# Output gates computed in the projection phase and loaded in the recurrence

### Which function is being tuned?

```python
xn = _layernorm(x)
q, k, v = [silu(causal_conv(einsum('btd,cd->bct', xn, W))) for W in (Wq, Wk, Wv)]   # C = 1024 channels
k = k / norm(k)
def step(S, xs):                       # over the tokens, per batch and head
    kt, vt, qt, at, bt = xs
    v_old = einsum('bhij,bhj->bhi', S, kt)
    upd = vt - at[..., None] * v_old
    S = clip(at * S + bt * upd[..., :, None] * kt[..., None, :], -5.0, 5.0)
    return S, einsum('bhij,bhj->bhi', S, qt)
y = scan(step, S0, ...)
g = silu(einsum('btd,cd->btc', xn, Wg) + bg)
out = x + einsum('btc,dc->btd', y * g, Wo) + moe(xn)
```

### What does the change do?

Gates of one block of 128 channels for one sequence are computed in 32 of the projection steps, 4 to 19 and 77 to 92: one half of 512 tokens before the step's own matmuls and one behind them, both in PSUM bank 6, with a Silu on ScalarE for each at the start and the end of its part of the step. The results go to a new tensor in device memory (16.8 MB in 64 stores). In the recurrence the matmuls and Silus of the gates are gone; two more loads per pair of chunks bring the gates with the residual rows, which are now loaded one slot earlier. GpSimd multiplies by the gate before `old_state` in every slot.

```diff
+    gate_steps = ([u for u in range(GATES_AT + 3, FIRST)] + [u for u in range(FIRST + E * PACE + 1, ALL)])[:HP * B]
+    FIRST_GATES = FIRST - GATES_AT - 3
...
+        gate_out = [t[:].rearrange("p n h -> p (n h)") for t in (dx, softplus)]
...
+        def gate_part(u):
+            return gate_steps.index(u) if u in gate_steps else None
...
+            def store_gate(n, half):
+                hp, b = divmod(n, B)
+                sp.wait_ge(gated_ready, 2 * n + half + 1)
+                sp.dma_start(dram["gate"][hp * P:(hp + 1) * P, b * T + half * 512:b * T + (half + 1) * 512],
+                             gate_out[n % 2][:, half * 512:(half + 1) * 512]).then_inc(gated_out[n % 2], 16)
...
+                n = gate_part(u + 2)
+                if n is not None:
+                    store_gate(n, 0)
                 sp.wait_ge(qkv_ready, u + 1)
                 sp.dma_start(dram["qkv"][a, hp * P:(hp + 1) * P, b * T:(b + 1) * T], act_out[:, u % NBUF, :]).then_inc(stored[u % NBUF], 16)
+                if n is not None:
+                    store_gate(n, 1)
...
+            def gate_half(n, half):
+                hp, b = divmod(n, B)
+                if n == 0 and half == 0:
+                    pe.wait_ge(wgo_in, 48)
+                    pe.wait_ge(cum_used, 2)
+                elif n == FIRST_GATES and half == 0:
+                    pe.wait_ge(oe_ready, E)
+                    pe.wait_ge(gated_ready, 2 * n)
+                else:
+                    pe.wait_ge(gated_ready, 2 * n + half)
+                mm(ps[6][:], wg[:, hp * P:(hp + 1) * P], xT[:, b * T + half * 512:b * T + (half + 1) * 512],
+                   start=True, stop=True).then_inc(gated_ps, 1)
...
+                n = gate_part(u)
+                if n is not None:
+                    gate_half(n, 0)
...
+                if n is not None:
+                    gate_half(n, 1)
...
+            def gate_half(n, half):
+                hp = n // B
+                act.wait_ge(gated_ps, 2 * n + half + 1)
+                if n == 0 and half == 0:
+                    act.wait_ge(wgo_in, 48)
+                    act.wait_ge(logs_ready, 2)
+                if n >= 2 and half == 0:
+                    act.wait_ge(gated_out[n % 2], n // 2 * 32)
+                nc.scalar.activation(gate_out[n % 2][:, half * 512:(half + 1) * 512], ps[6][:], ACT.Silu,
+                                     bias=bg[:, hp:hp + 1]).then_inc(gated_ready, 1)
...
             for u in range(ALL + 2):
+                n = gate_part(u)
+                if n is not None:
+                    gate_half(n, 0)
                 if u < ALL:
                     first_tap(u)
...
                     silu(u - 2)
                     if u - 2 in key_steps:
                         squares(key_steps.index(u - 2))
+                if n is not None:
+                    gate_half(n, 1)
...
-        gate = sb("gate", [P, HP, B, CK])
+        gate = sb("gate", [P, 2, 2, HP, CK])
...
+                    sp.dma_start(gate[:, j % 2, h, :, :], dram["gate"][:, tok(2 * j + h)].rearrange("(h p) t -> p h t", p=P)).then_inc(row_here[j % 2], 16)
...
-                if c % 2 == 0 and ok(c):
-                    load_rows(c // 2)
+                if c % 2 == 1 and ok(c + 1):
+                    load_rows((c + 1) // 2)
...
-                if f - LATE >= 1:
-                    pe.wait_ge(gate_ready, 4 * ((f - LATE - 2) // B + 1))
...
-            def gates(c, f):
-                t = tau(c)
-                pe.wait_ge(p_ready, min(f + 1, NCH))
-                pe.wait_ge(m_ready, min(f + 1, NCH))
-                for j in range(4):
-                    if j >= 2:
-                        pe.wait_ge(gate_ready, 4 * t + j - 1)
-                    for i in range(2):
-                        hp = 2 * j + i
-                        last = mm(ps[6 + j % 2][:, i * B * CK:(i + 1) * B * CK], wg[:, hp * P:(hp + 1) * P],
-                                  xT[:].rearrange("p (b t) -> p b t", b=B)[:, :, t * CK:(t + 1) * CK], start=True, stop=True)
-                    last.then_inc(gate_ps, 1)
...
-                if ok(c) and bat(c) == 1:
-                    gates(c, f)
...
-            def gates(c):
-                t = tau(c)
-                for j in range(4):
-                    act.wait_ge(gate_ps, 4 * t + j + 1)
-                    if j == 0 and t >= 1:
-                        act.wait_ge(yg_ready, B * t)
-                    for i in range(2):
-                        hp = 2 * j + i
-                        last = fn(gate[:, hp, :, :], ps[6 + j % 2][:, i * B * CK:(i + 1) * B * CK].rearrange("p (b t) -> p b t", b=B),
-                                  ACT.Silu, bias=bg[:, hp:hp + 1])
-                    last.then_inc(gate_ready, 1)
...
-                if ok(c) and bat(c) == 1:
-                    gates(c)
...
             def gated(c):
                 pool.wait_ge(yc_ready, c + 1)
-                pool.wait_ge(gate_ready, 4 * (tau(c) + 1))
+                j = c // 2
+                pool.wait_ge(row_here[j % 2], 64 * (j // 2 + 1))
                 if c >= 2:
                     pool.wait_ge(o_ps, (c - 2) // 2 + 1)
-                g.tensor_tensor(yg[:, c % 2, :, :], yc[:], gate[:, :, bat(c), :], ALU.mult).then_inc(yg_ready, 1)
+                g.tensor_tensor(yg[:, c % 2, :, :], yc[:], gate[:, j % 2, c % 2, :, :], ALU.mult).then_inc(yg_ready, 1)
...
-                if ok(c - 1) and bat(c - 1):
+                if ok(c - 1):
                     gated(c - 1)
                 if ok(c):
                     old_state(c)
                 if ok(z + 1):
                     values(z + 1)
-                if ok(c - 1) and bat(c - 1) == 0:
-                    gated(c - 1)
...
+        dram["gate"] = nc.dram_tensor("gate_scratch", (C, S), F32, kind="Internal").ap()
```

More of the change, by code:

```diff
@@ L94, in front @@
         rows_out = sb("rows_out", [P, 2, CT, D])
-        w_in, taps_in, moe_w_in = sems["w_in"], sems["taps_in"], sems["moe_w_in"]
+        w_in, taps_in, moe_w_in, wgo_in = [sems[n] for n in ("w_in", "taps_in", "moe_w_in", "wgo_in")]
         proj_ps, tap_ready, conv_chain, conv_ready = sem("proj_ps"), sem("tap_ready"), sem("conv_chain"), sem("conv_ready")
@@ L98, in front @@
         stored = [sem(f"stored{i}") for i in range(NBUF)]
-        pads, swap_ps, n2_ready, logs, scales = sem("pads"), sem("swap_ps"), sem("n2_ready"), sem("n2_logs"), sem("scales")
+        pads, swap_ps, n2_ready, logs = sem("pads"), sem("swap_ps"), sem("n2_ready"), sem("n2_logs")
         put_done, b1_ps, b1_ready = sem("put_done"), sem("b1_ps"), sem("b1_ready")
@@ L106, in front @@
         res_ready, res_out = sem("res_ready"), sem("res_out")
+        gated_ps, gated_ready, gated_out = sem("gated_ps"), sem("gated_ready"), [sem("gated_out%d" % i) for i in range(2)]
         raw = hidden[0:AROWS].rearrange("p a k t -> p (a k t)")[:, 0:S]
@@ L164, in front @@
         half_expert = next(e for e in range(E) if FIRST + e * PACE + 5 > norm_at[HALF_KEYS - 1])
+        wg, bg = big["wg"], big["bg"]
+        def gate_part(u):
+            return gate_steps.index(u) if u in gate_steps else None
         block = c2.enter_context(nc.Block())
@@ L206, in _ @@
             sp.wait_ge(res_out, 16 * NG)
+            for i in range(2):
+                sp.wait_ge(gated_out[i], HP * B // 2 * 32)
             sp.wait_ge(ab_out, 16 * 4)
@@ L338, in banks_free @@
                         pe.wait_ge(counted, 1)
+                        pe.wait_ge(gated_ready, 2 * FIRST_GATES)
                 elif part == 1:
@@ L491, in _ @@
             act.wait_ge(n2_ready, 3)
-            nc.scalar.activation(c_now[:], c_now[:], ACT.Exp).then_inc(scales, 1)
-            act.wait_ge(scales, 1)
+            nc.scalar.activation(c_now[:], c_now[:], ACT.Exp).then_inc(logs, 1)
+            act.wait_ge(logs, 3)
         @block.vector
@@ L743, in stream @@
         yc = sb("yc", [P, HP, CK])
-        gate = sb("gate", [P, HP, B, CK])
+        gate = sb("gate", [P, 2, 2, HP, CK])
         yg = sb("yg", [P, 2, HP, CK])
-        wg, wo, bg = big["wg"], big["wo"], big["bg"]
+        wo = big["wo"]
         row_in, row_out = sb("row_in", [P, 2, D]), sb("row_out", [P, 2, D])
@@ L759, in stream @@
          vt_ps, nvc_ready, nv_ready, rows_ready, inv_chain, back_ready, x11_ready, d1_ps, gt_ready, d2_ps, x12_ready,
-         z0_ps, r_ready, w_ps, w_ready, um_ready, s_ps, stg_ready, s_ready, y_ps, yc_ready, gate_ps, gate_ready, yg_ready,
+         z0_ps, r_ready, w_ps, w_ready, um_ready, s_ps, stg_ready, s_ready, y_ps, yc_ready, yg_ready,
          o_ps, o_ready) = [sem(n) for n in (
@@ L763, in stream @@
              "vt_ps nvc_ready nv_ready rows_ready inv_chain back_ready x11_ready d1_ps gt_ready d2_ps x12_ready "
-             "z0_ps r_ready w_ps w_ready um_ready s_ps stg_ready s_ready y_ps yc_ready gate_ps gate_ready yg_ready "
+             "z0_ps r_ready w_ps w_ready um_ready s_ps stg_ready s_ready y_ps yc_ready yg_ready "
              "o_ps o_ready").split()]
@@ L1304, in finish @@
```

(2 more changed lines are left out.)

### What does the profiler show before the change?

The page is one execution under the profiler, slowest core; times in us unless marked ns, Lnnn a source line. Parts: engine busy times, 40 slices in busy tenths (PEclk is TensorE's granted clock), DMA queues, the critical chain, the costliest instruction groups (busy, mean ns, idle before and its releaser), DMA issues.

```text
span 1475.6 us, 58230 instructions
## 1 busy us (share of the span) xinstructions
PE 1251.3 (85%) x25618; PEld 1037.5 (70%) x25618; DVE 1185.5 (80%) x1829; ACT 867.2 (59%) x1751; POOL 631.3 (43%) x632
## 2 busy tenths in 40 slices
PE   4774999988867277999999999999999999999881
PEld 2432665665534266889889889889889889888781
DVE  5898789888999569788788788778778788788715
ACT  3474667666755354666675666666665666664430
POOL 3376000000177253545555555555555555554320
PEclk9699899999997597999999999999999999999985
DMA  9263334333458642323323333333333333331100
GB/s 299 54 203 131 132 118 159 149 118 140 161 180 137 159 87 47 71 51 73 73 60 65 71 66 66 64 67 64 66 68 63 65 67 64 66 70 34 29 8 4
DMA packets 250785, 135.39 MB, mean 92 GB/s; under 512 B 213875, under 2 KB 231546, under 8 KB 250496
## 3 DMA queue, kind: packets, MB, share of 16 engines
q1 hardware_dynamic: 244576, 119.65, 30.2%
q0 software_dynamic: 5952, 11.97, 4.6%
HBM read 68.78 MB, written 64.49 MB: 90 GB/s over the span
## 4 chain that ended last, share of the span: by engine, by line
PE 52%; ACT 6%; DVE 5%; issue 3%; POOLq 0%; POOL 0%; ACTq 0%; DVEq 0%
PE PS L863 8%; PE PS L988 5%; PE PS L946 4%; PE PS L846 4%; PE PS L964 4%; PE PS L956 4%; PE PS L926 4%; PE PS L889 4%; PE PS L936 4%; PE PS L875 3%; PE PS L910 3%; PE PS L902 3%; PE PS L977 2%; ACT gam L1055 2%; DVE prod L1227 2%
## 5 line engine op out<-in xcount | busy, mean ns | idle before, releaser
L624 DVE SCALAR_TENSOR_TENSOR conv<-PS,taps,conv 128x1023 f32<-128x1023 f32 (+2 forms) x288 | 363.4, 1280 | 41.9 <-ACT conv L428 35.0
L377 PE MATMUL PS<-xT,w_qkv 128*128 128x512 f32 x384 | 208.5, 672 | 63.3 <-DVE conv L624 50.6
L377 PEld LDWEIGHTS PS<-xT,w_qkv 128*128 128x128 f32 x384 | 75.1, 211 | 152.5 <-DVE conv L624 75.4
L1180 POOL TENSOR_TENSOR nv<-nv,k_norm 128x512 f32<-128x512 f32 x64 | 66.9, 1045 | 235.8 <-ACT nv L1062 235.8
L428 ACT ACTIVATE conv<-PS,taps 128x1024 f32<-128x1024 f32 x96 | 106.5, 1109 | 76.3 <-PE PS L377 75.0
L1229 DVE TENSOR_REDUCE rows_x<-prod 128x2 f32<-128x2 f32 (+18 forms) x304 | 130.9, 431 | 10.5
L863 PE MATMUL PS<-kq 64*64 64x128 f32 x2048 | 130.6, 279 | 2.8 <-DVE pT L1287 2.1
L438 ACT ACTIVATE act_out<-conv,conv_bias 128x1024 f32<-128x1024 f32 x96 | 110.1, 1146 | 34.0 <-DVE conv L624 30.2
L1169 POOL TENSOR_TENSOR kg<-kq,gb 128x512 f32<-128x512 f32 x64 | 83.9, 1311 | 105.8 <-PE PS L964 99.9
L1055 ACT ACTIVATE gam<-PS,neg_cum 128x64 f32<-128x64 f32 x512 | 111.7, 329 | 16.7 <-PE PS L852 13.4
L1195 POOL TENSOR_TENSOR yg<-yc,gate 128x512 f32<-128x512 f32 x64 | 81.2, 1268 | 87.6 <-issue 53.1
(11 more groups left out here) (220 smaller groups left out, 3031.3 us busy)
## 6 DMA issues: line engine op xcount, KB each, us to landing
qkv_scratch<-act_out SPq DMA_DIRECT2D x96, 512.0 KB, 2.7
kq<-qkv_scratch SPq DMA_DIRECT2D x128, 256.0 KB, 4.0
v_in<-qkv_scratch SPq DMA_DIRECT2D x64, 256.0 KB, 5.3
moe_in<-zero SPq DMA_DIRECT2D x8, 320.0 KB, 6.7
rows_in<-moe_in POOLq DMA_DIRECT2D x8, 320.0 KB, 4.4
moe_out<-rows_out POOLq DMA_DIRECT2D x8, 320.0 KB, 3.1
res<-in_x SPq DMA_DIRECT2D x8, 256.0 KB, 7.0
w<-in_w SPq DMA_DIRECT2D x1, 2048.0 KB, 14.9
```

The source lines that it names most:

```text
L377: last = mm(ps[2 * (u % 3) + half][:], w[:, a, hp * P:(hp + 1) * P], xT[:, b * T + half * 512:b * T + (half + 1) * 512], start=True, stop= ...
L624: d.scalar_tensor_tensor(out=out, in0=pair_of(u)[:, 0:T - s], scalar=taps[:, hp, a, TAPS - 1 - s:TAPS - s], in1=out, op0=ALU.mult, op1=ALU ...
```

### How fast was the old version?

| | us |
|---|---|
| median of three runs (1467.52 to 1472.29) | 1470.74 |
| the profiled execution, its own time | 1477.16 |
| its span | 1475.6 |
| TensorE busy | 1251.3 (85%) |
| VectorE busy | 1185.5 (80%) |
| ScalarE busy | 867.2 (59%) |
| GpSimd busy | 631.3 (43%) |

### What did the forecast say?

The prediction took TensorE to pace the recurrence and a ring of TensorE and ScalarE through one bank to pace the front's gate steps. Front plus 61 us, recurrence minus 76 us, sum -15 us: 1456 us, range 1434 to 1484.

### What happened to the run time?

Run time went up by 1.7%.

The changed kernel takes 1492.99 us in the median of four runs (1487.68 to 1501.43), the kernel before 1469.13 us (1466.3 to 1472.29). The ratio is 1.0167, with a 95% interval from 1.0107 to 1.0228: slower by 1.7%, where 1456 us and faster was forecast. The profiled execution is the fastest of the four: 1487.68 us, with a span of 1485.9. That of the kernel before, 1477.16 us, was longer than any of the four timed ones. So the two profiles lie 10.5 us apart where the medians lie 24 apart, and what is read from them makes the loss look smaller than it is.

What follows compares the result with a forecast made beforehand.

Steps and rivals of the forecast that it cites:

- The saving in the recurrence: Recurrence: the gate block leaves TensorE, which sets the pace; at most 86 us over 16 rounds, taken as 76 us.
- The strongest way to a slower kernel: Recurrence: VectorE binds the shortened rounds, saving 48 us against 61 us in front, ending at 1484 us; slower had chance 0.25.
- The ring: Front, gate steps: gate half, projection, tap, silu, second gate Silu through one bank; 6.0 us without square, 6.4 on average.
- the size of the front's loss: Front: 32 of 96 projection steps get gate matmuls and Silus, adding 61 us in all.
- the first sixteen gate steps: Front, first 16 steps with gates: each grows by 2.5 us, 40 us together.
- 10 given back where the experts begin: Front: ScalarE had waited 10.28 us for the expert rows after the first 16 gate steps; about 10 us come back.
- the second sixteen: Front, second 16 gate steps: at 3.9 to 4.7 us each before, they take 102 instead of 71 us, 31 more.
- The chances: Whole kernel: 0.63 faster, 0.12 within 0.3%, 0.25 slower.

### Why was the prediction wrong?

- **Main cause of the slower kernel.** The gates left the recurrence, which gained about 70 us, and went into 32 projection steps of the front, which lost more. In these steps both halves of a block of gates go through one PSUM bank, and ScalarE emptied it for the second time only at the end of its part of the step, behind the tap, the silu of an earlier step and in some steps the square. TensorE could not begin the next step before that. A step thus took 5.72 us at the full clock, with a square 6.87, where VectorE's 3.9 us had set the pace, and the start of the recurrence moved back by 85.3 us between the two profiles. With the second gate Silu moved ahead of the silu and the square, and nothing else changed, the kernel took 1438.75 us instead of 1492.99.

- **The saving in the recurrence was right.** I took 76 us; from the first to the last state product it is 72.3 us, and with this half of the change alone the kernel took 68.5 us less than before (1398.45 against 1467.0). A round of four chunks fell from 54.9 to 50.0 us. The strongest way to a slower kernel that I had named was that VectorE would bind the shorter rounds and leave only 48 us of saving. It did not come about: VectorE, at 45 of 54.9 us before, is now busy 224.89 of 250 us, and TensorE with 240.22 still sets the pace. The forecast missed the sign by a route that it did not name.

- **The ring was foreseen, and its length too.** It is the chain that leads through the one bank from a gate half to the next. I had followed it through projection, tap, silu and second gate Silu: forecast 6.0 us, and with the square of 1.06 about 7.1; measured 5.72 and 6.87 at the full clock. (The terms that I listed add up to 5.8 and not 6.0.)

- **The step that failed is the size of the front's loss,** which I had put at 61 us: 40 in the first sixteen gate steps, less 10 given back where the experts begin, and 31 in the second sixteen. Between the two profiles it is 85 us, and that is still low: against an execution without gates in front it is 93, and with the gates added in front alone the kernel took 102.6 us more. Between the profiles the first sixteen steps grew by 48.7 us (108.7 against 60.0) and the second by 48.7 (116.6 against 67.9, where I had taken 71 for the latter); 12.2 us were given back. Three terms had been put at nothing.

    The first and largest is the low clock. At the full clock the first sixteen steps would take about 95 us (ten of 5.72, five of 6.8 to 6.87, and the last 3.72, since no gate half follows it), and they took 108.7. The second sixteen would take about 97 and took 116.6. Less the 9 us of the next term that makes some 24 us in both together, an estimate from the lengths of the steps; no run held the clock up and measured it. I had priced every matmul at the full clock, because it was 1.00 in the window of these steps before the change.

    The second is the store. There are two buffers for the gates, and in the second sixteen steps ScalarE waits three times for a store to land, in steps 9 us longer together than plain ring steps; without the stores the kernel took 1482.2 us, 11 less.

    The third is the start. The first gate matmul waits until VectorE has read the decays out of the same bank, and these reads stand behind convolution passes in VectorE's program; from step 0 to step 4 the kernel falls 8.7 us behind.

    These three exceed the miss of 24 us between the profiles. Against them stand the ring, about 5 us shorter in each sixteen steps than I had forecast, and some 7 us that the end of the front gives back (91.9 us behind at step 93, 85.3 at the first state product).

The low clock, in TensorE's timeline of the changed kernel:

```profile
450.15 2.08 PE L397 MATMUL PS<-xT,wg 128*128 128x512 f32 x2 [3.10 <-ACT softplus L523]
452.02 3.62 PE L416 MATMUL PS<-xT,w_qkv 128*128 128x512 f32 x4
```

After a wait of 3.10 us the gate half takes 2.08 instead of 1.12 us and the projection 3.62 instead of 1.88: the low one of the two levels, 1.2 instead of 2.4 GHz. Steps that are at this level for all or part of their matmuls take 7.4 to 10.2 us. The late start, in the timeline of all engines:

```profile
77.89 2.05 PE L397 MATMUL PS<-xT,wg 128*128 128x512 f32 x2 [10.29 <-DVE ln_n L718]
...
83.34 3.92 DVE L681 SCALAR_TENSOR_TENSOR conv<-PS,taps,conv 128x1023 f32<-128x1023 f32 x3 [5.60 <-ACT conv L469]
```

TensorE waits 10.29 us for VectorE, and the next convolution pass starts 5.60 us after VectorE ran dry.

On the clock, the Trainium skill says in "TensorE: Matmul & The Clock Gate", Part 1, that the throttled state is the default and activity releases it. The granted clock here agrees in direction, by the windows of 80 to 190 us (0.87 with TensorE busy 80 of 110 us, 0.99 with 98 of 110 in the shortened ring), but before the change it had been 1.00 with 14 of 25 us busy. With two matmuls that nobody reads added to each gate step it rose only to 0.93, and the kernel took 1489.0 us, 4 less, within the scatter; part of what the clock gave back went into longer waits for stores, one of 11.63 us.

- **The chances.** 0.63 for faster rested on a margin of 15 us between two terms of 61 and 76, one of which was a sum over a new dependence ring with every duration at its best. Each of the three missing terms could only lengthen it. The forecast of 61 was close to a lower bound, and was used as a middle.

- **Open.** What a clock held at the high level would have saved was not measured. Why executions of the same front differ by 12 us was not settled; in another one, with the clock at 0.83 instead of 0.87 from 80 to 190 us, the recurrence began 97 us later than in the kernel before. The late start was read from the trace and not removed in a run. Two banks for the gate halves, the obvious other way out of the ring, were not tried.

### What carries over to other kernels?

Work put into the idle time of an engine has to be priced as a ring: the chain of instructions that must end before the same buffer can be used again. The place of the emptying instruction in its engine's order can then decide the outcome: the same Silu 2.2 us earlier in 13 of 32 steps and 1.1 us in the others was worth 54 us (with a higher clock that came with it) and turned a slower kernel into a faster one. A bank that is reused at once is to be emptied as early as its engine's order permits, and work that nobody waits for at once goes behind it. When the ring is short, look for the next limit: without the gate stores the changed kernel took 11 us less, the one with the early Silu 24 us less. A sum of best-case durations along a new ring is a lower bound: low clock, landings of stores and the first use of a bank come on top, here at least 24 us on 61.

A difference between two profiles is worth no more than the two executions: set each one's own time beside its kernel's median first. Here that alone moved the front's loss from 85 to 93 us.

### What did the runs show of the hardware?

- A longer wait per step cost twice: with TensorE busy 80 of 110 us the granted clock was 0.87 and slow steps took up to 10.2 us instead of 6.9; in the shortened ring, with more work per time, it was 0.99. The mean busy share does not tell the level: before the change TensorE had held 1.00 with 14 of 25 us busy (110 to 135 us), in steps of 3.83 us with a wait of 1.84 in each. In the changed kernel the level also fell in plain ring steps with waits of 2.02 us (the projection at 148.87 us took 3.51 us instead of 1.88).
- Stores of 256 KB landed late where the experts' rows were fetched. With the early Silu their median from issue to landing was 3.1 to 3.2 us from 80 to 190 us, at a DMA share of 0.58, and no landing was waited for; from 440 to 510 us it was 5.5 to 7.2, and ScalarE waited up to 9.34 us for a buffer (the DMA share from 440 to 550 us was 0.74).
- The Silu of 128x512 from PSUM took 0.69 us, the copy of the same shape 0.60.
